# Weighted sums between the two halves of a step's scores, division directly behind the maximum

## The chip, the cores and the metric

The kernel runs on one core of a Trainium2 chip. The metric is the device time of one execution in microseconds (us), lower is better. TensorE (PE in the profile) multiplies matrices and transposes, VectorE (DVE), ScalarE (ACT) and GpSimd (POOL) work on rows, and SyncE (SP) issues the DMAs. Each engine takes its instructions in the order in which the kernel writes them. Where one engine needs what another makes, it waits on a semaphore; a wait holds everything behind it on its engine.

## The reference

Three layers, the first two with a residual sum around the layer norm of their input:

```
h = tok(x, itok)                       # soft alignment of 128 pairs of sequences -> (128, 128, 128)
h = h + attn(layernorm(h))             # 8 heads of 16, relative positions
h = h + ffn(layernorm(h))              # 8 experts by position in the batch
```

The change lies in the attention layer, and in the little that the kernel prepares for the feed-forward layer beside it. For each of the 128 batch entries b, with x the twice normalised rows (128 by 128):

```
q, k, v = split(x @ W_qkv.T)
scores  = (qu @ k.T + rel_shift(qv @ p.T)) / sqrt(16)      # 8 heads, 128 x 128 each
out     = softmax(scores) @ v                              # 8 heads, 128 x 16 each
h       = h + out @ W_out.T + b_out
```

Everything is float32.

## The kernel before

**Three phases.** The alignment takes the first 440 us, attention follows up to about 1143 us, and the feed-forward layer takes the rest. The change touches the attention phase, and of the feed-forward phase only which of two tiles a factor is read from.

**Attention: 16 groups of 8 steps.** A group g is 8 batch entries, a step b is one entry. A step works on several entries at a time, each at another stage. In step b of its round, TensorE does, in this order:

1. `turn_s`: it transposes the 8 centred score matrices of entry b (8 matmuls at L1025). It waits for `centre` of entry b on GpSimd (L863) and for the exponentials of b-1.
2. `turn_sums`: it transposes the weighted sums of b-1 (2 matmuls, L1042). It waits for their copy `copy_sums` (L1178) on ScalarE.
3. One of the extra pieces that stand ahead of the scores: `project` (b = 0 and 4), `turn_x` (1 and 3), `turn_o` (2 and 7), `keys` second half (5), `values` first half (6).
4. `scores`: content scores of entry b+2 (queries by keys) into bank 1 and position scores of entry b+5 into bank 0. Each is 4 strips of 32 rows. Four strips (position 0, content 1, position 2, content 3) go first and run side by side, the **first half**. TensorE then waits until they are finished (`s_half`), and the other four follow, the **second half**. The last content strip raises `s_s`, the last position strip `s_f`.
5. `weighted`: the exponentials of b times the values, with a column of ones for the sums of the softmax (16 matmuls of 32 columns, L1035). It waits for the exponentials of b (`s_pe`) and for the division of b-1 (`s_n`).
6. An extra piece behind: `queries` (b = 1 and 3), `keys` first half (4), `values` second half (6).

**ScalarE** in step b: `copy_sums` of b-1, `copy_q`, `copy_k` or `copy_v`, the exponentials of b (L1189), other copies, `apply_x` (b = 0 and 2), and last `copy_f` (L1183). `copy_f` empties bank 0, the position scores of b+5, and waits for `s_f`. A DMA writes them out and another reads them back shifted by a row (`put_scores`, `get_scores`), and VectorE needs them three steps on.

**VectorE** in step b: `add_scores` of b+1 (the sum at L1325, which waits for `s_s` and for the shifted scores, and the maximum at L1329). Then the residual (b = 0, 4), then statistics of group g+2 (`norm_h` at b = 1, 2; `norm_y` at b = 6, 7), then `divide` of b-1 (L1334, L1336), then `scale_h` of g+2 (b = 3, 4; L1310), which waits for a power on GpSimd (L845).

**GpSimd** in step b: `centre` of b+1, behind it the bias for the residual (b = 2, L868), powers (b = 3, 7) and two products and sums (`affine`, b = 5, 6).

**The end of the phase.** In the last two groups the statistics of g+2 are no longer needed. There VectorE prepares the first two tiles of the feed-forward layer: `moments_again(0)` in group 14 at b = 1, `second_norm(0)` at b = 4, `rows_once` at b = 5, and in group 15 `moments_again(1)` at b = 2 and `second_norm(1)` at b = 5. GpSimd takes the powers (`powers_again`) and SP fetches rows and stores and fetches factors (`rows_again`, `put_factors`, `get_factors`).

Of the kernel before, what the change touches and what calls it, by code (L numbers as in the profile page):

```python
# [19 lines left out]
GB = 8  # L20
# [17 lines left out]
def build(nc, t, out):  # L38
# [37 lines left out]
    with ExitStack() as ctx:  # L76
# [496 lines left out]
        st3 = sb("st3", [128, GB, 6])  # L573
        mv3 = sb("mv3", [128, GB, 2])
        pw3 = sb("pw3", [128, 2, GB])
        rs3 = sb("rs3", [128, 2, GB])
# [32 lines left out]
        with ExitStack() as p2:  # L609
# [112 lines left out]
            with nc.Block() as block:  # L722
                @block.sync
                def _(sp):
# [34 lines left out]
                    def put_factors(k):  # L759

                        sp.wait_ge(s_po3, 2 * k + 2)
                        sp.dma_start(c_dram[k % 2, :, :], rs3[:, 1, :]).then_inc(s_cp, 16)

# [24 lines left out]
                    def round_(g, s):  # L788
                        for b in range(GB):
                            if isinstance(g, int) and g == NG - 3:  # L790
                                if b == 6:
                                    rows_again(0)
                            if isinstance(g, int) and g == NG - 1:
                                if b == 1:
                                    put_factors(0)
                                if b == 2:
                                    sp.wait_ge(s_nf, 1)
                                    sp.dma_start(Hn[0][:, :, :].rearrange("p b d -> p (b d)"), h2_dram[1, :, :]).then_inc(s_hn[0], 16)
                                if b == 3:
                                    get_factors(0)  # L800
                                if b == 7:
                                    put_factors(1)
                            if isinstance(g, int) and g == NG - 2:
                                if b in (1, 2):
                                    expert(b - 1)
                                if b in (3, 4):
                                    expert_folded(b - 3)
                                if b == 6:
                                    rows_again(1)
                            if b + AHEAD < GB or before(g, NG - 1):  # L810
# [23 lines left out]
                def _(pool):  # L834
# [35 lines left out]
                    def powers_again(i):  # L870

                        pool.wait_ge(s_pi3, i + 1)
                        if i == 3:
                            pool.wait_ge(s_cp, 16)
                        pool.tensor_tensor(rs3[:, i % 2, :], pw3[:, i % 2, :], mhalf[:, :], ALU.pow).then_inc(s_po3, 1)

# [11 lines left out]
                    def round_(g, s):  # L888
                        more_2 = before(g, NG - 2)
                        for b in range(GB):  # L890
# [10 lines left out]
                            if more_2 and b == 7:  # L901
                                powers(g + 2, 1)
                            if isinstance(g, int) and g == NG - 2 and b in (3, 5):
                                powers_again((b - 3) // 2)
                            if isinstance(g, int) and g == NG - 1 and b in (4, 6):
                                powers_again(2 + (b - 4) // 2)

# [3 lines left out]
                def _(pe):  # L911
# [95 lines left out]

                    def scores(c, p, count):
                        content_ready(*c)
# [3 lines left out]
                        position(2, *p).then_inc(s_half, 1)  # L1013
                        content(3, *c).then_inc(s_half, 1)
                        pe.wait_ge(s_half, count)
                        content(0, *c)
                        position(1, *p)
                        content(2, *c).then_inc(s_s, 1)
                        position(3, *p).then_inc(s_f, 1)

                    def turn_s(g, b):
# [67 lines left out]
                    def round_(g, s):  # L1089
                        more = before(g, NG - 1)  # L1090
                        earlier = not (isinstance(g, int) and g == 0)
                        for b in range(GB):
# [26 lines left out]
                            if b + AHEAD < GB or more:  # L1119
                                scores(later(g, s, b + 2), later(g, s, b + AHEAD), g * (2 * PAIR * GB) + (2 * PAIR * (b + 1) + AT_START))  # L1120
                            elif b + 2 < GB:
                                content_alone(later(g, s, b + 2), g * (2 * PAIR * GB) + (2 * PAIR * (GB - AHEAD) + PAIR * (b + 1 - (GB - AHEAD)) + AT_START))
                            weighted(g, s, b)

# [147 lines left out]
                def _(v):  # L1272
# [79 lines left out]
                    def moments_again(k):  # L1352
                        v.wait_ge(s_hn[k], 16)
                        for b in range(GB):
                            last = v.bn_stats(st3[:, b, :], Hn[k][:, b, :])
                        link_again(last)
                        v.memset(idle3[:, :], 0.0)
                        for b in range(GB):
                            last = v.bn_aggr(mv3[:, b, :], st3[:, b, :])
                        link_again(last)  # L1360
                        v.tensor_scalar(pw3[:, 0, :], mv3[:, :, 1], 1e-5, None, ALU.add).then_inc(s_pi3, 1)

                    def second_norm(k):
                        v.wait_ge(s_po3, 2 * k + 1)
                        link_again(v.tensor_tensor(rr3[:, 0, :], mv3[:, :, 1], rs3[:, 0, :], ALU.mult))
                        link_again(v.tensor_tensor(rr3[:, 1, :], rr3[:, 0, :], rs3[:, 0, :], ALU.mult))
                        v.tensor_scalar(pw3[:, 1, :], rr3[:, 1, :], 1e-5, None, ALU.add).then_inc(s_pi3, 1)
# [55 lines left out]
                    def round_(g, s):  # L1423
                        more_2 = before(g, NG - 2)
                        earlier = not (isinstance(g, int) and g == 0)
                        for b in range(GB):
                            if b + 1 < GB or before(g, NG - 1):
                                add_scores(*later(g, s, b + 1))
                            if earlier and b == 0:
                                residual(g - 1, 1 - s, 0)  # L1430
                            if more_2 and b in (1, 2):
                                norm_h(g + 2, s, b - 1)
                            if earlier and b == 4:
                                residual(g - 1, 1 - s, 1)
                            if more_2 and b in (6, 7):
                                norm_y(g + 2, b - 6)
                            if b:
                                divide(g, b - 1)
                            elif earlier:
                                divide(g - 1, GB - 1)  # L1440
                            if more_2 and b in (3, 4):
                                scale_h(g + 2, s, b - 3)
                            if isinstance(g, int) and g == NG - 2:
# [21 lines left out]
        with ExitStack() as p3:  # L1465
# [19 lines left out]
            with nc.Block() as block:  # L1485
# [155 lines left out]
                def _(v):  # L1641
# [22 lines left out]

                    def first_norm(k, s):
                        v.wait_ge(s_tp, k)
                        for b in range(GB):
                            last = v.tensor_scalar(XF[:, b, :], Hn[s][:, b, :], mv3[:, b, 0:1], rs3[:, 0, b:b + 1], ALU.subtract, ALU.mult)
                        last.then_inc(s_nf, 1)
# [19 lines left out]

                    attended(0, 0)  # L1690
                    first_norm(1, 1)
                    pre = 2 * NORM_STEPS

                    def step(k, s, e, more):
# [9 lines left out]
                        if not last_two:  # L1704
                            first_norm(k + 2, s)
                        if more:
# [43 lines left out]
```

## Time and profile before

| | us |
|---|---|
| median of 3 runs | 1440.14 (1439.57 to 1442.39) |
| the profiled execution | 1438.92 |
| its span, first to last instruction | 1437.1 |

The busy shares over the whole span are PE 77%, DVE 74%, ACT 51% and POOL 33%. The span lies 1.8 us under the profiled execution's time. All times of rows below are counted from the start of the span. A score half appears in the trace as eight matmul records (two for each strip), of which only the first is shown where a half is meant.

### The profile page before, as it was taken

The page shows a single profiled execution, that of the slowest core. Times are in us where ns is not written, and L with a number is a line of the kernel's source. Part 1 is how long each engine was busy: PE and PEld are TensorE (multiplying, and loading weights), DVE is VectorE, ACT ScalarE, POOL GpSimd, SP SyncE. Part 2 cuts the span into 40 slices and gives each one's busy share as a digit, 9 for nine tenths or more (in the row PEclk, how much of TensorE's full clock was granted, in tenths as well). Part 3 has the DMA queues.
Part 4 walks back from the last instruction along what each step waited for, and adds up shares of the span by engine and source line. Part 5 has one row for each costly group of instructions (what it writes and reads, how often), then busy time and mean ns, then how long its engine had stood idle before and what let it go on. Part 6 is the DMA issues. An engine that isn't in the chain of part 4 may idle for free. (4 is left out here: it accounts for less than half of the span.)

```text
span 1437.1 us, 22913 instructions
## 1 busy us (share of the span) xinstructions
PE 1110.3 (77%) x7819; PEld 629.9 (44%) x7819; DVE 1069.9 (74%) x2550; ACT 738.9 (51%) x1104; POOL 468.8 (33%) x303
## 2 busy tenths in 40 slices
PE   5687788700003789889888889888989799999998
PEld 2333333300002355555555555556656444444443
DVE  4899999989996477787787787788787555555541
ACT  5434233300001577777777777777876244444443
POOL 0000000000002366666766666666665311111110
PEclk9999899955555699999999999999999899999999
DMA  4211211024434478898888888898889444444431
GB/s 126 60 59 81 95 59 59 0 88 175 168 126 135 138 229 233 253 266 256 239 256 254 243 245 243 248 267 251 248 263 277 148 132 148 147 150 146 149 122 52
DMA packets 215714, 245.64 MB, mean 171 GB/s; under 512 B 15566, under 2 KB 197326, under 8 KB 214094
## 3 DMA queue, kind: packets, MB, share of 16 engines
q1 hardware_dynamic: 215629, 244.48, 54.9%
q8 instruction: 58, 0.95, 0.3%
q14 instruction: 27, 0.21, 0.0%
HBM read 134.75 MB, written 105.50 MB: 167 GB/s over the span
## 5 line engine op out<-in xcount | busy, mean ns | idle before, releaser
L863 POOL TENSOR_TENSOR S_all<-S_all,mx 128x1024 f32<-128x1024 f32 x128 | 242.7, 1896 | 235.3 <-DVE mx L1329 235.3
L1325 DVE TENSOR_TENSOR S_all<-bank,BD 128x1024 f32<-128x1024 f32 x128 | 156.3, 1221 | 58.0 <-PE bank L973 54.4
L973 PE MATMUL bank<-KTm,QU 32*128 32x256 f32 x1024 | 181.6, 427 | 22.8 <-PE bank L973 20.8
L1183 ACT ACTIVATE FS<-bank 128x1024 f32<-128x1024 f32 x128 | 145.4, 1136 | 98.5 <-PE bank L973 97.0
L973 PE MATMUL bank<-Pm,QV 32*128 32x256 f32 x1024 | 184.7, 434 | 4.7 <-DVE S_all L1325 2.4
L1329 DVE TENSOR_REDUCE mx<-S_all 128x8 f32<-128x1024 f32 x128 | 156.2, 1220 | 4.4
L1632 ACT ACTIVATE HG<-bank,c 128x512 f32<-128x512 f32 x128 | 87.7, 686 | 124.3 <-PE bank L1571 121.1
L835 POOL MEMSET mhalf<- 128x8 f32 x1 | 0.1, 104 | 444.3 <-POOLq L190 444.3
L1189 ACT ACTIVATE PT<-bank 128x1024 f32<-128x1024 f32 x128 | 131.0, 1024 | 27.0 <-PE bank L1025 23.4
L1025 PE MATMUL bank<-ident,S_all 128*128 128x128 f32 x1024 | 138.0, 278 | 4.7 <-POOL S_all L863 4.6
L1025 PEld LDWEIGHTS bank<-ident,S_all 128*128 128x128 f32 x1024 | 115.3, 142 | 42.4 <-issue 41.7
L1578 PE MATMUL bank<-HG,W2n 128*128 128x512 f32 x256 | 133.2, 612 | 0.3 <-ACT HG L1632 0.3
L1065 PE MATMUL bank<-c,nextT 128*128 128x8 f32 x2 | 0.6, 358 | 163.8 <-PEq L190 163.8
L1571 PE MATMUL bank<-XA,W 128*128 128x512 f32 x256 | 126.2, 595 | 0.0
L1542 POOL TENSOR_TENSOR rs<-pw,mhalf 128x8 f32<-128x8 f32 x28 | 45.8, 1636 | 207.4 <-DVE pw L1658 196.8
L973 PEld LDWEIGHTS bank<-KTm,QU 32*128 32x128 f32 x1024 | 78.4, 183 | 75.1 <-PE bank L973 72.8
L1035 PE MATMUL bank<-PT,Vb 128*32 128x128 f32 x2048 | 82.8, 279 | 24.2 <-DVE On L1336 23.7
L973 PEld LDWEIGHTS bank<-Pm,QV 32*128 32x128 f32 x1024 | 79.6, 186 | 39.0 <-issue 22.3
L1688 DVE TENSOR_TENSOR Hr<-bank,Hr 128x512 f32<-128x512 f32 x32 | 22.0, 686 | 89.2 <-PE bank L1587 89.2
L1310 DVE TENSOR_SCALAR Y<-Hx,mv,rs 128x128 f32<-128x128 f32 x128 | 48.7, 443 | 48.8 <-POOL rs L845 48.8
L1192 ACT ACT_TABLE_LOAD x1 | 1.3, 1283 | 154.1 <-PEq L190 154.1
L386 ACT ACTIVATE KK<-bank,neg2A 128x512 f32<-128x512 f32 x31 | 21.3, 688 | 114.0 <-PE bank L300 114.0
(201 smaller groups left out, 2308.1 us busy)
## 6 DMA issues: line engine op xcount, KB each, us to landing
f_dram<-FS SPq DMA_DIRECT2D x128, 516.0 KB, 4.4
BD<-f_dram SPq DMA_DIRECT2D x128, 512.0 KB, 5.6
Hr<-h_dram SPq DMA_DIRECT2D x32, 512.0 KB, 5.7
kk_dram<-KK SPq DMA_DIRECT2D x6, 2056.0 KB, 6.3
KK<-kk_dram SPq DMA_DIRECT2D x6, 2056.0 KB, 9.2
h_dram<-late SPq DMA_DIRECT2D x16, 512.0 KB, 3.6
Hx<-h_dram SPq DMA_DIRECT2D x16, 512.0 KB, 6.1
h_dram<-Hr SPq DMA_DIRECT2D x16, 512.0 KB, 6.8
```

The source lines that it names most:

```text
L863: pool.tensor_tensor(S[b % 4][:, :, :], S[b % 4][:, :, :], mx[:, b % 4, :].unsqueeze(2).to_broadcast([128, HEADS, N]), ALU.subtract).then_ ...
L973: return pe.matmul(bank[:, 2 * r * N:2 * (r + 1) * N], left[rows, :], right[rows, :, :], start=True, stop=True)
L1025: last = pe.transpose(psum[2][:, h * N:(h + 1) * N], S[b % 4][:, h, :], ident[:, :])
L1035: last = pe.matmul(sums_bank[c * VW:(c + 1) * VW, j * N:(j + 1) * N], Vb[s][:, b, 4 * j + c, :], PT[b % 2][:, 4 * j + c, :], start=True, s ...
L1183: act.activation(FS[b % 4][:, :, 1:N + 1, :].rearrange("p a c z -> p a z c"), psum[0][:, :].rearrange("p (a z c) -> p a z c", a=HEADS // 2 ...
L1189: act.activation(PT[b % 2][:, :, :], psum[2][:, :].rearrange("p (h n) -> p h n", h=HEADS), ACT.Exp, scale=DK ** -0.5).then_inc(s_pe, 1)
L1310: last = v.tensor_scalar(Y[:, b, :], Hx[s][:, b, :], mv[0][:, b, 0:1], rs[:, 0, b:b + 1], ALU.subtract, ALU.mult)
L1325: v.tensor_tensor(S[b % 4][:, :, :].rearrange("p (a z) k -> p a z k", z=2), psum[1][:, :].rearrange("p (a z k) -> p a z k", a=HEADS // 2, ...
L1329: v.tensor_reduce(mx[:, b % 4, :], S[b % 4][:, :, :], AX.X, ALU.max).then_inc(s_m, 1)
L1571: pe.matmul(psum[3][:, (c % 2) * 512:(c % 2) * 512 + 512], W1[s][:, c * 128:(c + 1) * 128], XA[s][:, half * 512:(half + 1) * 512], start=T ...
L1578: last = pe.matmul(psum[2][:, 0:512], W2n[s][:, c, :], HG[half][:, c, :], start=(c == 0), stop=(c == FC - 1))
L1632: act.activation(HG[half][:, c, :], psum[3][:, (c % 2) * 512:(c % 2) * 512 + 512], ACT.Gelu, bias=c1[s][:, c:c + 1]).then_inc(s_gl, 1)
```

## The change

Four things change, all in the attention phase:

- TensorE: `scores` is cut in two. `weighted` of b stands between the first half and the second half, ahead of the wait on `s_half`. Only in the last steps of group 15, where no position scores are left, it stays behind.
- VectorE: `divide` of b-1 stands directly behind `add_scores`, ahead of the residual and of the statistics.
- The statistics of the second feed-forward tile move a group forward: `moments_again(1)` from group 15, b = 2 to group 14, b = 6; `second_norm(1)` from b = 5 to b = 1 of group 15. They get tiles of their own (`mv1`, `rs1`).
- What feeds and follows them moves too: `rows_again(1)` from group 14, b = 6 to group 13, b = 7; `powers_again(2)` from group 15, b = 4 to group 14, b = 7; `powers_again(3)` from b = 6 to b = 3 and `put_factors(1)` from b = 7 to b = 5 of group 15.

ScalarE's block is unchanged.

```diff
@@ SP
                             if isinstance(g, int) and g == NG - 3:
                                 if b == 6:
                                     rows_again(0)
+                                if b == 7:
+                                    rows_again(1)
...
-                                if b == 7:
+                                if b == 5:
                                     put_factors(1)
...
-                                if b == 6:
-                                    rows_again(1)
@@ GpSimd
-                        if i == 3:
-                            pool.wait_ge(s_cp, 16)
-                        pool.tensor_tensor(rs3[:, i % 2, :], pw3[:, i % 2, :], mhalf[:, :], ALU.pow).then_inc(s_po3, 1)
+                        pool.tensor_tensor((rs3, rs1)[i // 2][:, i % 2, :], pw3[:, i % 2, :], mhalf[:, :], ALU.pow).then_inc(s_po3, 1)
...
-                            if isinstance(g, int) and g == NG - 2 and b in (3, 5):
+                            if isinstance(g, int) and g == NG - 2 and b in (3, 5, 7):
                                 powers_again((b - 3) // 2)
-                            if isinstance(g, int) and g == NG - 1 and b in (4, 6):
-                                powers_again(2 + (b - 4) // 2)
+                            if isinstance(g, int) and g == NG - 1 and b == 3:
+                                powers_again(3)
@@ TensorE
-                    def scores(c, p, count):
+                    def scores_half(c, p):
                         content_ready(*c)
                         position_ready(*p)
                         position(0, *p).then_inc(s_half, 1)
                         content(1, *c).then_inc(s_half, 1)
                         position(2, *p).then_inc(s_half, 1)
                         content(3, *c).then_inc(s_half, 1)
+
+                    def scores_rest(c, p, count):
                         pe.wait_ge(s_half, count)
                         content(0, *c)
                         position(1, *p)
                         content(2, *c).then_inc(s_s, 1)
                         position(3, *p).then_inc(s_f, 1)
...
                             if b + AHEAD < GB or more:
-                                scores(later(g, s, b + 2), later(g, s, b + AHEAD), ...)
+                                scores_half(later(g, s, b + 2), later(g, s, b + AHEAD))
+                                weighted(g, s, b)
+                                scores_rest(later(g, s, b + 2), later(g, s, b + AHEAD), ...)
                             elif b + 2 < GB:
                                 content_alone(...)
-                            weighted(g, s, b)
+                                weighted(g, s, b)
+                            else:
+                                weighted(g, s, b)
@@ VectorE
                     def moments_again(k):
                         v.wait_ge(s_hn[k], 16)
+                        found = (mv3, mv1)[k]
...
+                        if k:
+                            v.wait_ge(s_po3, 2 * k)
+                        v.tensor_scalar(pw3[:, 0, :], found[:, :, 1], 1e-5, None, ALU.add).then_inc(s_pi3, 1)
...
                             if b + 1 < GB or before(g, NG - 1):
                                 add_scores(*later(g, s, b + 1))
-                            if earlier and b == 0:
-                                residual(g - 1, 1 - s, 0)
-                            if more_2 and b in (1, 2):
-                                norm_h(g + 2, s, b - 1)
-                            if earlier and b == 4:
-                                residual(g - 1, 1 - s, 1)
-                            if more_2 and b in (6, 7):
-                                norm_y(g + 2, b - 6)
                             if b:
                                 divide(g, b - 1)
                             elif earlier:
                                 divide(g - 1, GB - 1)
+                            if earlier and b in (0, 4):
+                                residual(g - 1, 1 - s, b // 4)
+                            if more_2 and b in (1, 2):
+                                norm_h(g + 2, s, b - 1)
+                            if more_2 and b in (6, 7):
+                                norm_y(g + 2, b - 6)
                             if more_2 and b in (3, 4):
                                 scale_h(g + 2, s, b - 3)
...
+                                if b == 6:
+                                    moments_again(1)
                             if isinstance(g, int) and g == NG - 1:
-                                if b == 2:
-                                    moments_again(1)
-                                if b == 5:
+                                if b == 1:
                                     second_norm(1)
```

## Rows read from the trace of the kernel before

**Rows 1.** Busy time of a stretch (count), PE, PEld, DVE, ACT, POOL, granted clock, DMA share, GB/s.
```profile
700.00:800.00 100.00, 89.91 (x985) 59.19 (x983) 78.54 (x195) 78.20 (x120) 63.76 (x40) 1.00 0.86 252
```

**Rows 2.** Waits between 600 and 1000 us: engine, line, releaser, us in total, times, longest.
```profile
ACT FS L1183 <- PE bank L973: 58.7, 60, 2.2
...
PE bank L1035 <- DVE On L1336: 15.0, 20, 0.8
...
PEld bank L1042 <- ACT OU L1178: 10.3, 30, 0.6
```

**Rows 3.** TensorE's timeline over steps 4, 5 and 6: start us, us, engine, line.
```profile
801.81 0.48 PE L973 MATMUL bank<-Pm,QV 32*128 32x256 f32 x1
...
802.69 0.48 PE L973 MATMUL bank<-KTm,QU 32*128 32x256 f32 x1 [0.17 <-PE bank L973]
...
804.19 0.64 PE L1035 MATMUL bank<-PT,Vb 128*32 128x128 f32 x16 [0.79 <-DVE On L1336]
...
808.30 0.48 PE L973 MATMUL bank<-Pm,QV 32*128 32x256 f32 x1
...
809.18 0.48 PE L973 MATMUL bank<-KTm,QU 32*128 32x256 f32 x1 [0.17 <-PE bank L973]
...
809.83 0.64 PE L1035 MATMUL bank<-PT,Vb 128*32 128x128 f32 x16
810.40 1.09 PE L1025 MATMUL bank<-ident,S_all 128*128 128x128 f32 x8
811.45 0.44 PE L1042 MATMUL bank<-ident,OU 128*128 128x128 f32 x2
```

**Rows 4.** ScalarE's timeline over the same steps.
```profile
804.89 0.38 ACT L1178 ACTIVATE OU<-bank 128x256 f32<-128x256 f32 x1 [0.28 <-PE bank L1035]
805.93 1.26 ACT L1163 ACTIVATE KTm<-bank,cols 128x512 f32<-128x512 f32 x2 [0.65 <-PE bank L935]
...
809.99 1.16 ACT L1183 ACTIVATE FS<-bank 128x1024 f32<-128x1024 f32 x1 [0.31 <-PE bank L973]
811.02 0.37 ACT L1178 ACTIVATE OU<-bank 128x256 f32<-128x256 f32 x1
```

**Rows 5.** VectorE's timeline: step 4, then step 5, then step 3 of the next group.
```profile
800.54 1.22 DVE L1325 TENSOR_TENSOR S_all<-bank,BD 128x1024 f32<-128x1024 f32 x1
...
803.75 0.29 DVE L1336 TENSOR_TENSOR On<-bank,rd 128x128 f32<-128x128 f32 x1
...
809.95 1.23 DVE L1325 TENSOR_TENSOR S_all<-bank,BD 128x1024 f32<-128x1024 f32 x1 [1.29 <-PE bank L973]
...
834.82 1.22 DVE L1329 TENSOR_REDUCE mx<-S_all 128x8 f32<-128x1024 f32 x1
...
839.74 1.11 DVE L1310 TENSOR_SCALAR Y<-Hx,mv,rs 128x128 f32<-128x128 f32 x4 [3.27 <-POOL rs L845]
840.77 1.22 DVE L1325 TENSOR_TENSOR S_all<-bank,BD 128x1024 f32<-128x1024 f32 x1
```

**Rows 6.** GpSimd's timeline: the bias of groups 0 and 13, one a group.
```profile
511.73 2.38 POOL L868 TENSOR_TENSOR Hr<-Hr,bout 128x1024 f32<-128x1024 f32 x1
...
1033.26 2.38 POOL L868 TENSOR_TENSOR Hr<-Hr,bout 128x1024 f32<-128x1024 f32 x1
```

**Rows 7.** VectorE's timeline in groups 14 and 15.
```profile
1070.00 0.17 DVE L1361 TENSOR_SCALAR pw<-mv 128x8 f32<-128x8 f32 x1
...
1107.74 1.22 DVE L1325 TENSOR_TENSOR S_all<-bank,BD 128x1024 f32<-128x1024 f32 x1 [0.71 <-DMA BD<-f_dram]
...
1110.58 1.63 DVE L1355 BATCH_NORM_STATS2 st<-Hn 128x6 f32<-128x128 f32 x8
...
1112.92 1.62 DVE L1361 TENSOR_SCALAR pw<-mv 128x8 f32<-128x8 f32 x1
1114.46 1.21 DVE L1325 TENSOR_TENSOR S_all<-bank,BD 128x1024 f32<-128x1024 f32 x1
...
1126.84 1.64 DVE L1365 TENSOR_TENSOR rr<-mv,rs 128x8 f32<-128x8 f32 x1
```

More of the change, by code:

```diff
@@ L574, in build @@
         mv3 = sb("mv3", [128, GB, 2])
+        mv1 = sb("mv3b", [128, GB, 2])
+        rs1 = sb("rs3b", [128, 2, GB])
         pw3 = sb("pw3", [128, 2, GB])
@@ L761, in put_factors @@
                         sp.wait_ge(s_po3, 2 * k + 2)
-                        sp.dma_start(c_dram[k % 2, :, :], rs3[:, 1, :]).then_inc(s_cp, 16)
+                        sp.dma_start(c_dram[k, :, :], (rs3, rs1)[k][:, 1, :]).then_inc(s_cp, 16)
                     def get_factors(k):
@@ L1019, in scores @@
                         position(3, *p).then_inc(s_f, 1)
+                    def scores(c, p, count):
+                        scores_half(c, p)
+                        scores_rest(c, p, count)
                     def turn_s(g, b):
@@ L1119, in round_ @@
                             if b + AHEAD < GB or more:
-                                scores(later(g, s, b + 2), later(g, s, b + AHEAD), g * (2 * PAIR * GB) + (2 * PAIR * (b + 1) + AT_START))
+                                scores_half(later(g, s, b + 2), later(g, s, b + AHEAD))
+                                weighted(g, s, b)
+                                scores_rest(later(g, s, b + 2), later(g, s, b + AHEAD), g * (2 * PAIR * GB) + (2 * PAIR * (b + 1) + AT_START))
                             elif b + 2 < GB:
                                 content_alone(later(g, s, b + 2), g * (2 * PAIR * GB) + (2 * PAIR * (GB - AHEAD) + PAIR * (b + 1 - (GB - AHEAD)) + AT_START))
-                            weighted(g, s, b)
+                                weighted(g, s, b)
+                            else:
+                                weighted(g, s, b)
                             if more and b == 1:
@@ L1358, in moments_again @@
                         for b in range(GB):
-                            last = v.bn_aggr(mv3[:, b, :], st3[:, b, :])
+                            last = v.bn_aggr(found[:, b, :], st3[:, b, :])
                         link_again(last)
-                        v.tensor_scalar(pw3[:, 0, :], mv3[:, :, 1], 1e-5, None, ALU.add).then_inc(s_pi3, 1)
+                        if k:
+                            v.wait_ge(s_po3, 2 * k)
+                        v.tensor_scalar(pw3[:, 0, :], found[:, :, 1], 1e-5, None, ALU.add).then_inc(s_pi3, 1)
                     def second_norm(k):
                         v.wait_ge(s_po3, 2 * k + 1)
-                        link_again(v.tensor_tensor(rr3[:, 0, :], mv3[:, :, 1], rs3[:, 0, :], ALU.mult))
-                        link_again(v.tensor_tensor(rr3[:, 1, :], rr3[:, 0, :], rs3[:, 0, :], ALU.mult))
+                        found, first = (mv3, mv1)[k], (rs3, rs1)[k]
+                        link_again(v.tensor_tensor(rr3[:, 0, :], found[:, :, 1], first[:, 0, :], ALU.mult))
+                        link_again(v.tensor_tensor(rr3[:, 1, :], rr3[:, 0, :], first[:, 0, :], ALU.mult))
                         v.tensor_scalar(pw3[:, 1, :], rr3[:, 1, :], 1e-5, None, ALU.add).then_inc(s_pi3, 1)
@@ L1663, in moments, with first_norm @@
                         v.tensor_scalar(pw3[:, 1, :], rr3[:, 1, :], 1e-5, None, ALU.add).then_inc(s_pi3, 1)
-                    def first_norm(k, s):
+                    def first_norm(k, s, found, first):
                         v.wait_ge(s_tp, k)
                         for b in range(GB):
-                            last = v.tensor_scalar(XF[:, b, :], Hn[s][:, b, :], mv3[:, b, 0:1], rs3[:, 0, b:b + 1], ALU.subtract, ALU.mult)
+                            last = v.tensor_scalar(XF[:, b, :], Hn[s][:, b, :], found[:, b, 0:1], first[:, 0, b:b + 1], ALU.subtract, ALU.mult)
                         last.then_inc(s_nf, 1)
@@ L1690, in _ @@
                     attended(0, 0)
-                    first_norm(1, 1)
+                    first_norm(1, 1, mv1, rs1)
                     pre = 2 * NORM_STEPS
@@ L1704, in step @@
                         if not last_two:
-                            first_norm(k + 2, s)
+                            first_norm(k + 2, s, mv3, rs3)
                         if more:
```

## The prediction

> **What bounds the kernel now.** I read the busy time of a stretch of the attention phase first. TensorE works 89.91 us in 100 at full clock, VectorE 78.54, ScalarE 78.20 [rows 1]. No engine is full, so the time is set by chains between them, and the list of waits comes next. There are three that the change can touch, each given per group of 8 steps (400 us hold ten groups): ScalarE idles 5.9 us ahead of `copy_f`, for the second half of the scores; TensorE idles 1.5 us ahead of `weighted`, for the division; it waits 1.0 us for the copied sums ahead of `turn_sums` [rows 2]. The last two look like gifts to this change. The first decides it.
>
> The timelines of one step show why. First half of scores at 808.30, second half at 809.18, so 0.88 apart, of which the engine idles 0.17; `weighted` 0.65 after that, at 809.83; the next `turn_s` 0.57 on, at 810.40; `turn_sums` at 811.45 [rows 3]. ScalarE starts `copy_f` at 809.99, 0.81 behind the second half, and `copy_sums` only at 811.02, 1.03 behind `copy_f` [rows 4]. `turn_sums` follows 0.43 later. `weighted` had been finished at 810.47, so the sums were ready 0.55 us before they were copied: in ScalarE's order `copy_f` stands ahead of `copy_sums`. TensorE itself could have gone on to `turn_sums` at about 811.27 (eight transposes at 0.11 each behind 810.40). The chain that sets this step is first half, second half, `copy_f`, `copy_sums`, `turn_sums`, extra piece, next first half.
>
> A group takes (1033.26 - 511.73)/13 = 40.12 us [rows 6].
>
> **TensorE's new order.** The number of instructions stays the same. First half to `weighted` is taken as 0.65, what second half to `weighted` is now, and `weighted` to second half as 0.57, what `weighted` to `turn_s` is [rows 3]. Three effects:
> - The wait for the first half disappears under `weighted`. Step time on TensorE: 0.88 + 0.65 + 0.57 = 2.10 before, 0.65 + 0.57 + 0.65 = 1.87 after. Gain 0.23 us a step, if TensorE's own stream is the chain.
> - The second half starts 0.65 + 0.57 = 1.22 behind the first instead of 0.88. So `s_s` and `s_f` are 0.34 later. `copy_f`, and with it `copy_sums` behind it, and `add_scores`, are 0.34 later against the first half. `turn_sums` then stands at 1.22 + 0.81 + 1.03 + 0.43 = 3.49 behind the first half, before 0.88 + 2.27 = 3.15. TensorE could be there at 1.87 + 0.87 = 2.74. The stall there grows from 0.18 to 0.75, and where no extra piece stands behind the scores the step is 0.34 longer, not 0.23 shorter.
> - The second half now also stands behind whatever `weighted` waits for: the exponentials of b, and the division of b-1. The division is released by the maximum of b+1, and that by the second half of the step before. Second half to sum 0.77 (809.18 to 809.95), sum and maximum 2.39, reciprocal 0.23, product to `weighted` 0.44 (803.75 to 804.19) and 0.57 make a ring of 4.40 us a step, shorter than the mean step of 40.12/8 = 5.02. It binds only at single steps. [rows 3, 5]
>
> At one place this order is priced by a range. No row shows `weighted` followed by strips. The lower end is the 0.44 us that four times 0.11 us take with no cost at the change of tiles, the upper 0.64 us of `weighted` itself plus 0.18, the 0.88 less 0.70 that the drained second half shows now [rows 3]. I take 0.57, since `weighted` to `turn_s` is the nearest row; the ends are -0.13 and +0.25 a step.
>
> The Trainium skill has a rule here, in TensorEngine Tiling (Array Packing), section Key Properties: changing the tiling mode drains the engine. The new order has one more such change in a step (strips, columns, strips). If the drain costs what the 0.57 already holds above 0.44, the sum stands; if it costs the upper end, it is rival C.
>
> **A group, walked through.** "Later" is against the first half's start in the same step before.
> - Step 4. The sum of scores of entry 5 (800.54) releases the first half at 801.81, as before. `weighted` waits for the division. Without the residual's 0.60 ahead of it the product starts at 803.15, `weighted` at 803.59 (before 804.19). The second half starts at 804.16, not 802.69: 1.47 later. `copy_f` and so `copy_sums` follow, at 802.69 + 1.47 + 0.81 + 1.03 = 806.00 instead of 804.89. The copy of the keys behind, 0.38 on, is at 806.38, before 805.93, and the second half of the keys and the first half of step 5 hang on it: 0.45 later [rows 3 to 5].
> - Step 5: +0.34 by `copy_f`, step 6 starts 0.79 later.
> - Step 6: +0.34, but the copy of the values behind had waited for TensorE, so step 7 starts 0.7 later.
> - Step 7: before, `weighted` waited 0.7 for a division behind statistics. That goes, and pays for `copy_f`: step 0 starts 0.5 later.
> - Steps 0 and 1: +0.27 each, step 2 starts 1.0 later.
> - Step 2: the second half is 1.33 later, and so is the sum of entry 4 in step 3, unless it recovers 0.16 that it started late before.
> - Step 3: the maximum (834.82), `centre`, the power on GpSimd, `scale_h` (839.74) and the next sum (840.77) are one chain of 5.95 us that nothing in the change shortens. The next group's sum of entry 5 is 1.17 to 1.33 later [rows 5].
>
> So a group gets 1.25 us longer: of the seven links with +0.34 (2.4 us) and step 4 (1.5 us), what stood waiting anyway takes back 2.6. Thirteen groups: +16.3. The first group's beginning, which isn't preceded by such a chain: +0.7.
>
> **VectorE's new order** costs no instruction. The division must find `turn_sums` done. It stands 2.39 behind the sum, 1.22 + 0.77 + 2.39 = 4.38 behind the first half; `turn_sums` is done at 3.49 + 0.50 = 3.99. So it waits for nothing where nothing stands behind the scores. The gain is counted above (steps 4 and 7): 1.5 us a group at most [rows 2].
>
> **The last two groups.** In group 14 the same links lengthen the chain, with no power to wait for: about +2.1 us by its end. The moved moments take 1.63 + 0.75 us, and cost up to 0.9 behind the sum at step 6. In group 15 they free 1110.58 to 1114.46, 3.88 us in which VectorE held up the next sum; 0.71 us of waiting for the shifted scores (and like it a step before) absorb a part of the lateness [rows 7]. After that the sum of entry 4 is about level with before (-0.2). The second norm, moved to b = 1, freed 2.0 us at step 5, of which TensorE's own work leaves 0.6 to 2: -1.2. The powers are one for one and lie beside GpSimd's idle time; a stretch of 100 us has 63.76 of it busy [rows 1]. SP's own queue gets no added wait: what `rows_again(1)` waits for was written four groups before, and its transfer, a group earlier, lies beside a DMA share of 0.86 [rows 1] that I price at nothing.
>
> One instruction of these, `pw` at L1361, took 1.62 us at 1112.92 and 0.17 at 1070.00, and a similar one 1.64 at 1126.84 [rows 7]; each time GpSimd was at work. The Trainium skill (SBUF — State Buffer, section Who interferes with whom) says the two engines share a port pair, held for a whole instruction, and the other blocks; the trace agrees, 1.62 against 0.17. Where the moments move to, `centre` should be over, so 2.4 us; by the rule, with `centre` still running, up to 3.9, which would add 1.5 us to the total.
>
> **Sum.** 0.7 + 16.3 + 2.1 + 0.9 - 3.2 (what takes the end of 14 to -0.2 in 15) - 1.2 = +15.6. Against the profiled execution's 1438.92 (span 1437.1) that is 1454.5; the median of the runs is 1.2 above the profiled one, so 1456.
>
> **Rivals.**
> - A, faster: TensorE's stream and the two waits on the division are what counts, and `copy_f` isn't in the way. Then 1.5 us a group go [rows 2], 14 times 21 us: 1419, and with 0.23 in all eight steps 1393. It needs that `copy_sums` isn't held by `copy_f`. Against it: 811.02 is `copy_f` plus 1.03, though `weighted` had ended at 810.47 [rows 3, 4]. Between the two, partial gains give 1420 to 1437.
> - B, no change: the waits saved balance the links, for example if the switch after `weighted` costs 0.44 and the lateness of step 4 is eaten by the keys. 7 x 0.13 = 0.9 a group less, 13 groups 12 us: 1443, and with any gain at step 1 or 2 1440.
> - C, much slower: the switch costs its upper end, 0.25 more in the six to seven links on the chain: 1.6 a group, 14 groups 23 us: 1479. It begins to decide where `weighted` to second half is over 0.6.
> - D: the division in front now waits for `turn_sums` and holds back VectorE's statistics behind it. The margin is 0.39; late by 0.3 in four steps a group it would add 1.2 a group, 1472.
>
> **Numbers.** Forecast 0.62, A 0.12, B 0.10, C 0.08, D 0.08. The forecast's own range is 1448 to 1463. The range for 8 in 10 reaches over most of B, D and half-way to C: 1441 to 1474. A measurement of this kernel can tell about 0.2%, 2.9 us, from no change. Slower by more than that: forecast, C, D and a third of B, 0.81. Within it 0.07, faster 0.12.
>
> **What would show it.** In the changed kernel: first half to second half about 1.22 in steps without a wait; `copy_f` 0.8 behind the second half and `copy_sums` 1.03 behind that; `turn_sums` waiting 0.7 to 0.8 for ScalarE; the wait of `weighted` on the division gone at b = 7 and still 1.1 at b = 4; 41.2 to 41.5 us a group by GpSimd's bias; no 3.88 us on VectorE in group 15. The prediction is wrong if the group is 40 us or shorter, if `copy_sums` starts right behind `weighted`, or if second halves start much later than 0.57 behind `weighted`.

## The result, and the profile after

The changed kernel is slower: 1472.74 us (1469.55 to 1473.81), the kernel before beside it 1439.86. The ratio is 1.0222, with a 95% interval of 1.0208 to 1.0237, so +32.9 us. The forecast was 1456, +16: the direction is right, the loss is twice as large. 1472.74 lies above the forecast's own range (1448 to 1463) and just inside the range for 8 in 10 (1441 to 1474), whose upper part had been drawn for rivals C and D. Neither of them is what happened, so that it still fell inside is luck.

GpSimd's bias appears once a group. Its first and 14th instance, by the timeline of GpSimd after:

```profile
514.47 2.37 POOL L870 TENSOR_TENSOR Hr<-Hr,bout 128x1024 f32<-128x1024 f32 x1
...
1065.25 2.37 POOL L870 TENSOR_TENSOR Hr<-Hr,bout 128x1024 f32<-128x1024 f32 x1
```

A group takes (1065.25 - 514.47)/13 = 42.37 us, before 40.12 [rows 6]: +2.25, where 1.25 had been forecast. From there to the last write of the phase nothing is lost (109.9 us before, 109.7 after). Thirteen times 2.25 is 29.2 of the 30.7 us between the two spans (1437.1 and 1467.8): the whole loss lies in groups 0 to 13. The first bias itself is 2.7 us later, but 2.6 of that are there ahead of anything that the change touches: VectorE's first `powbase`, at the end of the alignment, stands at 456.17 instead of 453.56, and over the kernels of this study at 453.1 to 456.2. The forecast's +0.7 for the first group's beginning was thus 0.1.

The waits between 600 and 1000 us after (engine, line, releaser, us in total, times, longest) answer [rows 2]:

```profile
ACT FS L1193 <- PE bank L973: 111.2, 65, 3.7
...
DVE Y L1320 <- POOL rs L847: 32.7, 10, 3.3
...
PEld bank L1048 <- ACT OU L1188: 25.7, 37, 0.9
...
PE bank L1041 <- DVE On L1346: 19.2, 22, 1.1
```

ScalarE waits nearly twice as long for the second half (111.2 against 58.7), the wait for the copied sums is 25.7 instead of 10.3, and the wait of `weighted` on the division has grown from 15.0 to 19.2, though it had been forecast to go at b = 7. It did go there. At b = 4 it is 1.07 (1.1 forecast), and eight more waits of 1.07 stand in step 3, where there was none before. Step 3, then step 4 of one group after:

```profile
858.94 0.64 PE L1041 MATMUL bank<-PT,Vb 128*32 128x128 f32 x16 [1.07 <-DVE On L1346]
...
866.15 0.65 PE L1041 MATMUL bank<-PT,Vb 128*32 128x128 f32 x16 [1.07 <-DVE On L1346]
```

The waits in step 3 are explained below. What did not change is `scale_h`'s wait for the power, 3.27 us a group in both kernels.

TensorE after, step 5 of a group (one record for each half), and below it ScalarE over the same step, answer [rows 3, 4]:

```profile
828.29 0.48 PE L973 MATMUL bank<-Pm,QV 32*128 32x256 f32 x1
...
828.93 0.64 PE L1041 MATMUL bank<-PT,Vb 128*32 128x128 f32 x16
829.51 0.48 PE L973 MATMUL bank<-KTm,QU 32*128 32x256 f32 x1
...
830.15 1.09 PE L1031 MATMUL bank<-ident,S_all 128*128 128x128 f32 x8
831.76 0.44 PE L1048 MATMUL bank<-ident,OU 128*128 128x128 f32 x2 [0.52 <-ACT OU L1188]
...
830.32 1.14 ACT L1193 ACTIVATE FS<-bank 128x1024 f32<-128x1024 f32 x1 [0.65 <-PE bank L973]
831.34 0.38 ACT L1188 ACTIVATE OU<-bank 128x256 f32<-128x256 f32 x1
```

In this step the times are as forecast to 0.02 us. First half to `weighted` 0.64, `weighted` to second half 0.58, together 1.22; `copy_f` 0.81 behind the second half, `copy_sums` 1.02 behind that, `turn_sums` at 3.47 behind the first half (3.49 forecast). `weighted` ended at 829.57 and its sums were copied 1.77 us later. The profile calls 0.52 us of that a wait of `turn_sums`, where 0.7 to 0.8 had been announced; the difference is only that the prediction counted the eight transposes as 0.87 and not as the 1.09 shown.

What the prediction had not priced stands in step 2. The timelines of VectorE and GpSimd in two groups after, one after the other:

```profile
811.98 0.17 DVE L1305 TENSOR_SCALAR powbase<-mv 128x8 f32<-128x8 f32 x1
...
811.98 2.41 POOL L870 TENSOR_TENSOR Hr<-Hr,bout 128x1024 f32<-128x1024 f32 x1
...
850.43 1.22 DVE L1339 TENSOR_REDUCE mx<-S_all 128x8 f32<-128x1024 f32 x1
...
853.59 2.39 DVE L1305 TENSOR_SCALAR powbase<-mv 128x8 f32<-128x8 f32 x1
855.89 1.21 DVE L1335 TENSOR_TENSOR S_all<-bank,BD 128x1024 f32<-128x1024 f32 x1
...
851.73 1.90 POOL L865 TENSOR_TENSOR S_all<-S_all,mx 128x1024 f32<-128x1024 f32 x1 [2.51 <-DVE mx L1339]
853.59 2.36 POOL L870 TENSOR_TENSOR Hr<-Hr,bout 128x1024 f32<-128x1024 f32 x1
```

The same step in the kernel before, VectorE, then GpSimd:

```profile
829.42 1.22 DVE L1329 TENSOR_REDUCE mx<-S_all 128x8 f32<-128x1024 f32 x1
...
832.13 0.51 DVE L1295 TENSOR_SCALAR powbase<-mv 128x8 f32<-128x8 f32 x1
...
830.72 1.90 POOL L863 TENSOR_TENSOR S_all<-S_all,mx 128x1024 f32<-128x1024 f32 x1 [2.05 <-DVE mx L1329]
832.57 2.38 POOL L868 TENSOR_TENSOR Hr<-Hr,bout 128x1024 f32<-128x1024 f32 x1
```

VectorE's last operation of the statistics works on 128 by 8 numbers. It now starts within a hundredth of a microsecond of the bias, in all 14 groups. In 3 of 14 groups it takes 0.17 us, in 11 it takes 2.39, until the bias is over, and the next sum of scores waits behind it. Before it took 0.51 in all of them: it started 0.44 us ahead of the bias, and the 0.34 above its own 0.17 are the end of `centre`. From bias to bias, two intervals that begin without a collision are 41.62 and 41.61 us long, and the third, the last of the 13, 40.95 (that one was the shorter before too, 39.88 against 40.12). The ten that begin with a collision are 42.66 on average. The eight new waits of `weighted` in step 3 are the eight groups between 600 and 1000 us in which the operation took 2.39.

So the theory to test (T in the expectations below) had two causes: the place between the halves, as forecast, and a **collision** between VectorE and GpSimd.

### The profile page after: what moved, and what is told of

Its sections match the earlier page's. It is cut to its first block and busy times, and to the rows that moved or that the text cites. A ratio compares the mean times of both kernels' runs of the same rounds, so it can differ in the third digit from the quotient of the medians.

```text
span 1467.8 us, 22913 instructions
## 1 busy us (share of the span) xinstructions
PE 1110.6 (76%) x7819; PEld 628.2 (43%) x7819; DVE 1083.8 (74%) x2550; ACT 725.5 (49%) x1104; POOL 470.4 (32%) x303
## 5 line engine op out<-in xcount | busy, mean ns | idle before, releaser
L1041 PE MATMUL bank<-PT,Vb 128*32 128x128 f32 x2048 | 83.1, 279 | 32.9 <-DVE On L1346 30.3
L1041 PEld LDWEIGHTS bank<-PT,Vb 128*32 128x32 f32 x2048 | 50.0, 109 | 77.2 <-issue 65.2
```

The lines of the kernel that those rows point to most:

```text
L1041: last = pe.matmul(sums_bank[c * VW:(c + 1) * VW, j * N:(j + 1) * N], Vb[s][:, b, 4 * j + c, :], PT[b % 2][:, 4 * j + c, :], start=True, s ...
```

## The experiments

Times are compared by the ratio to the kernel before, measured beside each; "worth" below is that ratio less 1, times 1440 us. The changed kernel is +32.0 in this measure.

### e1: the weighted sums back behind the second half

```diff
                                 scores_half(...)
-                                weighted(g, s, b)
                                 scores_rest(...)
+                                weighted(g, s, b)
```

> The changed kernel with the weighted sums behind the second half again; the division stays in front and the statistics stay moved. Theory T (two causes: the second half of the scores 0.34 us later holds the copy of the position scores, and with it the copied sums, about +1.4 us a group; and VectorE's small operation ahead of the power starts in the same moment as GpSimd's bias and loses 2.4 us to it, about +1.0 us in the groups where it happens): the first cause goes, the second stays, because it hangs on the order on VectorE alone. 40.1 to 41.0 us a group, 1440 to 1450 us. Rival R (the weighted sums between the halves are the whole loss, no collision counts): the division in front only helps, about 0.8 us a group, so 1425 to 1435 us.

Measured 1447.93 us, ratio 1.0042 (1.0027 to 1.0057), +6.0. That is theory T's range, and so is the group, 40.96 us. The collision is there in all 14 groups. VectorE, then GpSimd, in this kernel:

```profile
839.46 0.21 DVE L1344 RECIPROCAL rd<-bank 128x8 f32<-128x8 f32 x1 [0.23 <-PE bank L1048]
...
841.49 2.07 DVE L1305 TENSOR_SCALAR powbase<-mv 128x8 f32<-128x8 f32 x1
...
841.16 2.37 POOL L870 TENSOR_TENSOR Hr<-Hr,bout 128x1024 f32<-128x1024 f32 x1
```

The reciprocal waits 0.23 for the turned sums and so moves the small operation 0.32 us behind the start of the bias: here it always loses, and takes 2.07 us.

### e2: the division back behind the statistics

```diff
-                            divide(...)
                             residual, norm_h, norm_y
+                            divide(...)
```

> The changed kernel with the division behind the residual and the statistics again, the weighted sums stay between the halves. Theory T: no collision with GpSimd's bias any more (the small operation takes about 0.5 us, as in the kernel before), but the weighted sums wait for a division that stands behind up to 2 us of statistics, and the second half of the scores behind them: 43.5 to 45 us a group, 1485 to 1510 us. Rival R: the place of the division doesn't matter for the chain, and without it the collision's 10 us are saved: 1455 to 1465 us.

Measured 1548.32 us, ratio 1.0736 (1.0700 to 1.0771), +106. The sign is T's, the size is beyond it. A group takes 48.2 us. There is no collision, as T had it: the small operation starts 0.44 us ahead of the bias again and takes 0.51. In the waits between 600 and 1000 us:

```profile
PE bank L1041 <- DVE On L1346: 56.2, 57, 2.0
```

With `weighted` between the halves, everything that VectorE does between a maximum and a division delays the second half, and with it the next sum and the next maximum. It is inside the ring of 4.40 us, and comes on top of it in each of the six steps that have such work. I had priced it as a delay at single steps. The two moves of the change belong together: the place between the halves without the division in front would have cost three times as much.

### e3: the bias a step earlier

```diff
-                            if b == 2:
+                            if b == 1:
                                 residual(g, s)
```

> The changed kernel with GpSimd's bias for the residual (2.4 us) one step earlier in each group (b = 1 instead of 2), nothing else. Theory T: the small operation at L1305 never takes 2.4 us, all groups are 41.4 to 41.7 us long as the two without a collision were, and the time falls by 8 to 13 us, to 1460 to 1465. Rival (the collision lies beside other waits): 1470 to 1474, and the small operation's time changes without effect.

Measured 1460.02 us, ratio 1.0131 (1.0097 to 1.0165), +18.9, so 13.1 us less than the changed kernel. T's range, at its lower edge in the time (1460 to 1465), and in the mean group: (1049.55 - 510.39)/13 = 41.47 us by the bias. The operation at L1305 takes 0.98 us at most. VectorE's groups between 500 and 1060 us (last: busy us, mean ns), the changed kernel first, then this one:

```profile
L1305 DVE TENSOR_SCALAR powbase<-mv 128x8 f32<-128x8 f32 x13 | 24.4, 1880 | 0.4
```

```profile
L1305 DVE TENSOR_SCALAR powbase<-mv 128x8 f32<-128x8 f32 x14 | 4.3, 307 | 0.5
```

With the collision the waits of `weighted` in step 3 go as well (600 to 1000 us, 19.2 in the changed kernel):

```profile
PE bank L1041 <- DVE On L1346: 11.3, 13, 1.1
```

### e11: the same move in the kernel before

> The kernel before with GpSimd's bias a step earlier and nothing else, the control for the runs in which the bias was moved. Theory T: there was no collision to remove, so nothing moves: 1438 to 1443 us. Rival (the earlier bias is a gain by itself, and part of what was put down to the collision is that): 1425 to 1435 us.

Measured 1440.15 us, ratio 1.0010 (0.9996 to 1.0025). The interval holds 1: in the kernel before, the earlier bias is no gain by itself. So what it takes off in e3 is put down to the collision, whose 2.39 us it ends.

### e9: weighted sums behind and the bias earlier

> The changed kernel with the weighted sums behind the second half again, and GpSimd's bias a step earlier: the division in front and the moved statistics without the collision. Theory T (the division in front is a gain of some 0.8 us a group that the collision turned into a loss): no operation at L1305 over 0.6 us, 39.2 to 39.6 us a group, 1425 to 1434 us, faster than the kernel before. Rival R2 (the division in front costs by itself, for instance because it waits for the turned sums and holds up what stands behind it): 1440 to 1448 us.

Measured 1424.90 us, ratio 0.9895 (0.9878 to 0.9911), -15.1: faster than the kernel before, and 0.1 us below T's range. A group is 39.39 us long, inside it; the operation at L1305 takes 0.67 us at most, where T had 0.6. This is the division in front and the moved statistics with nothing against them, and the wait of `weighted` on the division is gone (15.0 us in 400 before):

```profile
PE bank L1041 <- DVE On L1346: 1.9, 10, 0.2
```

R2 falls. The difference to e1 says that the collision costs 21 us in this order, the difference to e3 that the place between the halves costs 34.0 us.

### e6: the moved statistics alone

> The kernel before with the moved statistics of the second feed-forward tile alone (both orders, on TensorE and VectorE, as before). Theory T: the 16 groups up to group 13 don't change, 3 to 5 us go in the last group: 1435 to 1438 us. Rival (what leaves group 15 comes back in group 14 and in the fetch of the rows): 1439 to 1442 us.

Measured 1436.57 us, ratio 0.9981 (0.9968 to 0.9994), -2.7. In T's range (1435 to 1438): a small gain, hardly above what can be measured. In the trace, 1.6 us of it lie between the 14th bias and the end of the phase.

### e4 and e12: the copied sums first

```diff
 # ScalarE, step b
-    copy_sums(b - 1)              # first thing in the step
     ...
+    copy_sums(b)
     copy_f(b + 5)                 # last thing in the step
```

e4 is that on the changed kernel, e12 that with the earlier bias.

> The changed kernel with ScalarE's order in a step changed: the copy of the weighted sums ahead of the copy of the position scores, instead of behind it. Theory T: the sums are copied 1.35 us behind the first half instead of 3.06, TensorE doesn't wait for them any more, and a step is set by TensorE's stream and the ring through maximum and division (4.40 us). 38.5 to 41 us a group, 1420 to 1450 us. Rival (the order on ScalarE is no cause, the second half's lateness acts through the sum of scores and the tile change): 1465 to 1475 us.

> The changed kernel with two moves: ScalarE copies the weighted sums ahead of the position scores, and the bias is a step earlier. Against the run with the earlier bias alone (1460.0) it shows what the order on ScalarE is worth without collisions. Theory T (the second half holds the copied sums behind the copy of the position scores): 15 to 25 us of the 35 that the place between the halves costs come back, 1435 to 1445 us. Rival (the ring through maximum and division is the larger part): less than 10 us come back, 1450 to 1460 us.

e4: 1457.74 us, ratio 1.0099 (1.0066 to 1.0131), +14.3; neither range. It still collides in 8 of 14 groups. e12: 1448.06 us, ratio 1.0064 (1.0046 to 1.0081), +9.2. Against e3 9.7 us of the 34 come back (by the intervals, give or take 5). That is less than T expected and what the rival had (less than 10); the time lies between the two ranges. TensorE in e12 in steps 5, 6 and 7:

```profile
815.12 0.64 PE L1041 MATMUL bank<-PT,Vb 128*32 128x128 f32 x16
...
819.53 0.64 PE L1041 MATMUL bank<-PT,Vb 128*32 128x128 f32 x16 [0.23 <-DVE On L1344]
...
824.12 0.64 PE L1041 MATMUL bank<-PT,Vb 128*32 128x128 f32 x16
```

```profile
ACT OU L1188 <- PE bank L1041: 66.0, 54, 3.3
...
PE bank L1041 <- DVE On L1344: 32.6, 50, 1.1
```

With the copied sums out of the way the next limit shows at once: `weighted` follows `weighted` after 4.41 us and then 4.59, where the prediction had worked out a ring of 4.40. TensorE waits for the division 50 times in 400 us. ScalarE now waits for `weighted`.

### e10, e8 and e13: the power ahead of the centring

```diff
 # GpSimd, step 3
+    powers(g + 2, 0)
     centre(b + 1)
-    powers(g + 2, 0)
```

All three have the earlier bias too. In e10 the weighted sums stand behind; in e13 between the halves; in e8 between, with the copied sums first.

> As the kernel before it in this call, and in addition GpSimd takes the first power of a group ahead of the centring of its step (b = 3) instead of behind it. Theory T: the chain from the maximum through centring and power to the scaling and the next sum, 5.95 us in the kernel before, is the anchor of every group; the power now ends before that maximum and 1.5 to 3 us a group go: 1385 to 1412 us. Rival (the anchor is only one of several equal chains, ScalarE's copies take over at once): under 0.5 us a group, 1418 to 1430.

> The changed kernel (weighted sums between the halves, division in front) with three further moves: ScalarE copies the weighted sums ahead of the position scores, GpSimd's bias a step earlier, and the first power ahead of the centring at b = 3. Theory T: with the copy of the sums out of the way, the order between the halves doesn't cost its 1.4 us a group any more, and the anchor of 5.95 us is gone too: 37.5 to 39.5 us a group, 1400 to 1430 us. Rival (the ring second half, maximum, division, weighted sums is itself the loss): slower than the same moves with the weighted sums behind, by 10 us or more.

> The changed kernel with the earlier bias and the earlier power, weighted sums between the halves, ScalarE's order as it was. Against the same with the weighted sums behind (0.9825 of the kernel before) it gives the price of the place between the halves once the power is no anchor, and against the one that also copies the sums first (0.9859) the price of ScalarE's order there. Theory T3 (the price of the place comes mainly through ScalarE's order: copied sums behind the copy of the position scores): 1440 to 1455 us, 20 us or more above the one with the sums first. Rival (it comes mainly through the late sum of scores, which the power's chain then carries into the next group, and that is gone): 1420 to 1430 us.

e10: 1416.72 us, ratio 0.9825 (0.9803 to 0.9846), -25.2. It is the fastest kernel of this study. Its time lies between the two ranges, 1.3 us below the rival's and 4.7 above T's: it gains 10 us on e9 where T had expected 13 to 40, and 0.87 us a group where the rival had under 0.5 and T 1.5 to 3. The anchor of 5.95 us is gone (GpSimd, then VectorE):

```profile
822.00 1.64 POOL L847 TENSOR_TENSOR rs<-powbase,mhalf 128x8 f32<-128x8 f32 x1 [0.24 <-DVE powbase L1305]
824.96 1.90 POOL L865 TENSOR_TENSOR S_all<-S_all,mx 128x1024 f32<-128x1024 f32 x1 [1.31 <-DVE mx L1339]
...
825.24 2.47 DVE L1320 TENSOR_SCALAR Y<-Hx,mv,rs 128x128 f32<-128x128 f32 x4
```

The power is done before the division of that step, and `scale_h` waits for nothing. But it now starts while `centre` runs (824.96 to 826.86) and takes 2.47 us instead of 1.12: the same kind of collision at another place. A group is 38.5 us long instead of 39.4. Which chain sets it now was not followed through.

e13: 1437.82 us, ratio 0.9977 (0.9961 to 0.9994), -3.3. The place between the halves costs 22 us here, against 34 with the anchor. It lies between the two ranges, nearer to T3's. e8: 1420.13 us, ratio 0.9859 (0.9829 to 0.9890), -20.3, in T's range. The order on ScalarE takes back 17 of these 22. What is left between e8 and e10 is 5 us, and their intervals overlap. ScalarE's wait for the second half in 400 us, e13, then e8:

```profile
ACT FS L1193 <- PE bank L973: 92.7, 70, 2.3
```

```profile
ACT FS L1193 <- PE bank L973: 23.3, 73, 0.4
```

So the price of the place between the halves is about 34 us with the anchor in place and 22 without it, and ScalarE's order accounts for 17 of these 22. The 12 us between 34 and 22 are what the place costs only where the power's chain stands behind it. That this chain carries the late sum of scores into the next group is what the prediction had argued; no trace was followed to show it. The parts can't simply be added up either: with the anchor in place ScalarE's order brought back 9.7 us (e12), without it 17. Each of them is a difference of two or more ratios and uncertain by 4 to 7 us. The lengths of the groups give the same picture: the place costs 2.1 us a group with the anchor (41.47 against 39.39) and 1.5 without (39.99 against 38.52), of which ScalarE's order takes back 1.2 (38.78).

## Why the prediction was right or wrong, point by point

**What bounds the kernel: confirmed.** Chains between engines and not a full engine. TensorE's busy time per group is 35.8 us in both kernels (357.17 us in 400 before, 338.15 after); ScalarE's wait for the second half nearly doubled.

**TensorE's new order: confirmed.** 1.22 between the halves (1.22 forecast), `turn_sums` 3.47 behind the first half (3.49). The switch after `weighted` costs what the row of `weighted` before `turn_s` had shown: 0.58 against 0.57. The Trainium skill's rule (TensorEngine Tiling (Array Packing), Key Properties) that a change of the tiling mode drains the engine is not refuted by that. As an estimate, a drain at this place costs at most 0.14 us: 0.58 less the 0.44 that four of the transposes at 0.11 take, which is as many columns as 16 times 32. Rival C, with 0.25 more, is out.

**The group walked through: close.** Without collisions a group is 41.6 us long in the changed kernel and 41.47 in e3, where 41.2 to 41.5 had been forecast. e3 as a whole, 1460, is the kernel that the prediction described as 1456. Behind that sum stand errors of both signs. Steps 5, 6, 7 and 0 start 0.31, 0.63, 0.50 and 0.28 us later than before, where 0.45, 0.79, 0.7 and 0.5 had been worked out. From step 0 to step 1 it then took 4.61 us (842.44 to 847.05), 0.3 more than worked out, and `turn_s` there waits 0.25 for `centre`. Step 2 is 1.04 later, 1.0 forecast: that the two cancel is luck.

**The step that failed: VectorE's new order "costs no instruction".** In number it costs none. But the division ahead of the statistics moves them by 0.44 us against the maximum. Before, the last of them started 2.71 us behind the maximum (829.42 to 832.13), while `centre` was ending; now it starts 3.16 behind it (850.43 to 853.59), and that is also where the bias follows `centre`. The trace of before held all of this: GpSimd starts `centre` 1.30 behind the maximum (829.42 to 830.72) and the bias 1.85 after that (832.57), 3.15 in all, and the distances are the same after (850.43, 851.73, 853.59). I walked three engines through the group, and took GpSimd only where another one waited for it. The prediction put nothing in its sum for it. This missing term is 13.1 us (e3), about 40% of the whole loss; by the intervals of the two ratios it is uncertain by some 5 us.

The prediction had named the rule itself, for another place, and the row that it showed there (1.62 us at 1112.92 [rows 7]) was a collision with this same bias. GpSimd in the kernel before:

```profile
1112.15 2.36 POOL L868 TENSOR_TENSOR Hr<-Hr,bout 128x1024 f32<-128x1024 f32 x1
```

The prediction read it as GpSimd being at work and asked only after `centre`. The Trainium skill (SBUF — State Buffer, section Who interferes with whom) says that VectorE and GpSimd share a port pair, that some instructions of VectorE need it, `tensor_scalar` among them where it runs in a 2-port mode, and that whoever issues first has it for the whole instruction while the other is fully blocked. The runs agree: at the same start the operation took 0.17 or 2.39 us in the changed kernel, and nothing between; 0.32 us behind the bias it took 2.07.

**The division's gain: mis-sized from the other side.** With the weighted sums behind, it is worth 12.4 us (e9 less e6), by the bias 0.76 us a group (40.15 against 39.39). The prediction had 1.5 us a group at most. In the changed kernel the wait at b = 7 went and the one at b = 4 stayed, as forecast; that the total grew all the same is the collision, which brings 1.07 us in step 3 (in e3 the total is 11.3).

**The last two groups.** Forecast -1.4 us, measured -0.3 from the 14th bias to the end of the phase, with one collision in it, and -2.7 in all for the statistics alone (e6). The small operation of the moved moments was free of a collision (0.17 us), as forecast. The second norm's first operation wasn't: it again took 1.64 us beside `centre` (1142.67), as at 1126.84 before [rows 7].

**The rivals.** A fell for the reason given: `copy_sums` stands behind `copy_f`, as the step shown has it. B did not come: no balance, but a loss. (Its 1443 is 1456 less 12, so 1444; nothing hangs on it.) D did not come in the changed kernel. Its mechanism, the division waiting for the turned sums, is seen in e1 (0.23 us) and makes the collision certain there.

The sum then is: -2.7 (statistics) -12.4 (division) +34.0 (place between the halves) +13.1 (collision) = +32.0. The four are differences along one row of kernels (before, e6, e9, e3, changed), so they add up by construction; in another order of removal the parts differ, as the collision does: 21 us with the weighted sums behind, 13.1 with them between.

## What to carry to other kernels

An instruction that moves by half a microsecond on a busy engine changes what it runs beside. Where two engines share a port, the walk through a period must carry both of them to the end, also the pieces for which no one waits; a large operation in the path of a tiny one is the dangerous pair. And before a piece that waits for something is put in front of work that others wait for, ask whether what it waits for is released by that same work: then a ring is closed, and what stands inside it can add to every step, as in e2.

When pieces are moved on one engine, the order on the engines that consume them has to follow. The sums were ready 1.8 us before they were copied, since the consumer's order was left as it was.

## What the runs showed of the hardware that I had not expected

The collision is a race that is decided anew in each group: with both instructions within a hundredth of a microsecond, VectorE's was first in 3 of 14 groups and waited in 11 (in e4, with the same starts, 6 and 8). It makes the groups of one execution 41.6 or 42.7 us long. With VectorE 0.32 us behind, in e1, it lost 14 times out of 14.

The same bias, a step earlier, cost nothing that can be measured in the kernel before (e11: ratio 1.0010), though it pushes `centre` of the next step back by some tenths, so that the small operation there takes up to 1.42 us: an operation of 2.4 us is free or costs 13 us, by where it stands.
